# Second expert product of four of eight experts as three fp16 products, in three of four rounds

## The chip, the cores and the metric

The kernel runs on one core of one Trainium2 chip. The metric is the device time of one execution in microseconds (us); a kernel's time is the median of its runs. A separate execution was recorded by the hardware profiler, and the rows below come from it.

## The reference

The input x is 8 sequences of 512 tokens of 128 channels, fp32. It is layer-normalised to xn, and two branches are added to x and to xn:

```python
x = L0_attn_x; xn = layernorm(x)
# attention branch
q, k, v = split(rms_norm(xn) @ w_qkv.T); q = rms_norm(q); k = rms_norm(k)
w = cumsum(exp(k)); kv = cumsum(exp(k) * v)
y = sigmoid(q) * kv / (w + 1e-6)
u, g = split(y @ w_swiglu.T)
attn = xn + (u * silu(g)) @ w_out.T
# expert branch, one group for each sequence; 8 experts, 2 chosen for a token, 64 places each
probs = softmax(xn @ w_router); dispatch = one_hot(place of a token in its expert)
h = gelu(expert_in @ wi)              # 128 -> 512, for each expert
expert_out = h @ wo                   # 512 -> 128: the second expert product
ffn = sum over experts and places of expert_out * probs * dispatch
out = x + attn + ffn
```

## The kernel before, in words

The sequences are taken in four pairs n (`PAIRS` = 4, g = 0 and 1 within a pair); a pair has 8 tiles of 128 tokens. Each engine has one in-order list of steps, written out by hand: `first_round`, then `middle_round(a)` for a = 1, 2, 3, then `last_round`. In `middle_round(a)` the second half of pair b = a - 1 (cumulative sums, experts, output) is interleaved with the first half of pair a (normalisation, q, k and v, routing). The rounds are called by b below: b=0, b=1, b=2 are the three middle rounds. Engines wait for each other on semaphores at the start of a step (`wait_ge`). There are eight PSUM banks, shared by the constants in lines 150 to 159, so many waits only say that a bank was read by its last user.

TensorE (PE) products of fp32 quality are mostly made from fp16 halves: a value v is split into hi = fp16(v) and lo = fp16(v - hi), and three products hi*hi, lo*hi, hi*lo are summed (`HALVES`, line 314). That is so for `project` (q, k, v; line 380), `route` (341), `swiglu` (446) and `expert_up` (the first expert product, 512). `expert_down(n, ep)` (line 518, product at 537) is in fp32: for expert pair ep it multiplies `hid` of two experts (64 stationary columns each, one in each half of the array's columns) by `wo_sb` (128 moving columns), 2 x 4 x 2 = 16 products, each of which is two instructions in the trace. `attention_out` (552) and the transposes `turn_w`, `turn_kv`, `turn_eq` are fp32 too. `combine` (561) gathers the expert outputs, weighted and split into `eo_hi`, `eo_lo`, and adds them to the same bank.

ScalarE (ACT) makes the hi halves of the weights (`round_wi`, 692), reads `project` out of PSUM (`copy_qkv`, 704 to 707), and does exp, log, tanh and `gelu` (764, which writes `hid`). Exp and log need another function table than gelu and tanh; `load_exp_ln` (669) and `load_gelu_tanh` (673) switch. VectorE (DVE) makes lo halves (`rest_wi` 883, `y_low` 1052), the running sums (`sum_w` 996, `sum_kv` 1005), statistics of x (889, 898), `normalise_x` (907), the choice of experts (917 to 938), `count`, `slots` and `place` (965, 973, 983; `place` writes the 0/1 matrix D), `eo_high` and `eo_low` (1085, 1092) and `finish` (1101). GpSimd (POOL) does the powers (1252, 1274, 1305: `rms`), halves of xn, `add_x` (1293, res = x + xn) and `weigh_v` (1311). SyncE (SP) issues the DMAs: x loads (232), DMA transposes of xn (252) and of D (259), stores (264).

`keep_clock` (line 316) issues dummy products on PE in the first round, where it would else be idle. The step `dispatch` (467) needs D; `combine` needs the last `eo_low` and the transposed D.

Of the kernel before, what the change touches and what calls it, by code (L numbers as in the profile page):

```python
# [32 lines left out]
def layer(nc, x, w_qkv, w_swiglu, w_out, w_router, wi, wo, out):  # L33
# [13 lines left out]
    with ExitStack() as ctx:  # L47
# [31 lines left out]
        wo_sb = sb("wo_sb", [P, E, KF, H])  # L79

# [13 lines left out]
        res = sb("res", [P, PAIRS, GJ, H])  # L94
        xnT = [sb(f"xnT{g}", [P, 2, T], F16) for g in range(G)]
        qkv = [sb(f"qkv{g}", [P, J, QKV]) for g in range(G)]
        sq = [sb(f"sq{g}", [P, J, 2, H]) for g in range(G)]
# [43 lines left out]
        eo_lo = sb("eo_lo", [P, EP, G, H], F16)  # L141
        out_sb = [sb(f"out_sb{g}", [P, J, H]) for g in range(G)]
# [8 lines left out]
        LOGITS_B, POS_B, GATE_B = 4, 5, 0  # L151
        PROJ_B = ((2, 6, 0, 3), (5, 6, 1, 6))
        TW_B, TKV_B, TQ_B = (6, 5), (4, 3), (1, 6)
        U_B, V_B = (7, 2), (2, 4)
        EIN_B = ((0, 3), (7, 2))
        HID_B = (7, 2, 4, 7, 1, 3, 3, 5)
        EO_B = (5, 4, 1, 0)
        WARM_B, WARM_N = (7, 5, 4, 6, 5, 2), (3, 3, 3, 3, 2, 2)
        ACC_B = (7, 4)
# [49 lines left out]
        eo_done = sem("eo_done")  # L209
        eo_hi_ready, eo_lo_ready = sem("eo_hi_ready"), sem("eo_lo_ready")  # L210
# [15 lines left out]
        def _(sp):  # L226
# [39 lines left out]
            def first_round():  # L266
                load_x(0, 1)
                load_x(0, 0)
                load_w_in()
                load_wi()  # L270
                load_w_gate()
                transpose_x(0, 0)
                transpose_x(0, 1)
                load_wo()
                transpose_D(0)

            def middle_round(a):
                b = a - 1
                load_x(a, 0)
                load_x(a, 1)  # L280
# [19 lines left out]
        def _(pe):  # L300
# [15 lines left out]
            def keep_clock(i):  # L316
# [5 lines left out]
                if i == 5:  # L322
                    pe.wait_ge(qkv_read[0], nth(0, J, 0))
# [4 lines left out]
            def route(n):  # L328
# [4 lines left out]
                if n == 0:  # L333
                    pe.wait_ge(wT_copied, 6)
                    pe.wait_ge(wT_rest_ready, 5)
# [10 lines left out]
            def project(n, g, j):  # L346
# [3 lines left out]
                if (g, j) == (0, 0):  # L350
                    pe.wait_ge(gated_ready[0], n)
                    if n == 0:
                        pe.wait_ge(wT_copied, 3)
                        pe.wait_ge(wT_rest_ready, 3)
                elif (g, j) == (0, 1):
                    pe.wait_ge(den_ready[1], n)
# [3 lines left out]
                elif (g, j) == (0, 2):  # L360
                    pe.wait_ge(gate_copied[0], n)
                    pe.wait_ge(gate_copied[1], n)
                elif (g, j) == (0, 3):
                    if n > 0:
                        pe.wait_ge(hid_ready, nth(n - 1, E, 6))
                elif (g, j) == (1, 0):
                    if n > 0:
                        pe.wait_ge(hid_ready, nth(n - 1, E, 7))
                elif (g, j) == (1, 1):
                    pe.wait_ge(qkv_read[0], nth(n, J, 1))  # L370
                elif (g, j) == (1, 2):
                    if n == 0:
                        pe.wait_ge(wT_copied, 3)
                        pe.wait_ge(wT_rest_ready, 3)
                    if n > 0:
                        pe.wait_ge(eo_lo_ready, nth(n - 1, EP, 2))
                elif (g, j) == (1, 3):
                    pe.wait_ge(qkv_read[1], nth(n, J, 1))
# [5 lines left out]
            def positions(n):  # L384
# [3 lines left out]
                pe.wait_ge(qkv_read[1], nth(n, J, 0))  # L388
# [5 lines left out]
            def turn_w(n, g):  # L394
                pe.wait_ge(eqw_ready[g], n + 1)
                if g == 0:
                    pe.wait_ge(qkv_read[1], nth(n, J, 3))
                elif g == 1:
                    pe.wait_ge(counted_ready, n + 1)
# [4 lines left out]
            def turn_kv(n, g):  # L404
                pe.wait_ge(kv_ready[g], n + 1)
                if g == 0:
                    pe.wait_ge(out_ready[1], n)
                    if n == 0:
                        pe.wait_ge(logits_ready, n + 1)
                elif g == 1:  # L410
                    pe.wait_ge(ein_copied[0], nth(n, 2, 1))
# [14 lines left out]
            def swiglu(n, g):  # L426
# [965 lines left out]
```

## Time and profile before

| what | value |
|---|---|
| median of 3 runs | 164.59 us (164.45 to 166.67) |
| profiled execution, its own time | 164.92 us |
| its span, first to last instruction | 163.2 us |
| mean granted clock of PE, share of full | 0.969 |
| busy: PE, DVE, ACT, POOL | 147.1, 131.0, 121.4, 80.3 us |

The span is what the rows below cover; 1.7 us of the execution's time lie around it. Times in rows are microseconds from the start of the span unless they say ns. "PE" is matmul, "PEld" weight load. A busy engine is not yet a bound: what an engine waited for is another view.

### The profile page before, as it was taken

The page shows a single profiled execution, that of the slowest core. Times are in us where ns is not written, and L with a number is a line of the kernel's source. Part 1 is how long each engine was busy: PE and PEld are TensorE (multiplying, and loading weights), DVE is VectorE, ACT ScalarE, POOL GpSimd, SP SyncE. Part 2 cuts the span into 40 slices and gives each one's busy share as a digit, 9 for nine tenths or more (in the row PEclk, how much of TensorE's full clock was granted, in tenths as well). Part 3 has the DMA queues.
Part 4 walks back from the last instruction along what each step waited for, and adds up shares of the span by engine and source line. Part 5 has one row for each costly group of instructions (what it writes and reads, how often), then busy time and mean ns, then how long its engine had stood idle before and what let it go on. Part 6 is the DMA issues. An engine that isn't in the chain of part 4 may idle for free.

```text
span 163.2 us, 4964 instructions
## 1 busy us (share of the span) xinstructions
PE 147.1 (90%) x1774; PEld 110.7 (68%) x1774; DVE 131.0 (80%) x332; ACT 121.4 (74%) x363; POOL 80.3 (49%) x126
## 2 busy tenths in 40 slices
PE   3394984899998999999999999999999999999991
PEld 0122431489885687798865897997847968988790
DVE  1788739499999995989998986999989956999531
ACT  3208987999937999899539999897389999893200
POOL 5388059970792269804860869118905695000000
PEclk9999567799999999999999999999999999999999
DMA  4986892912033004970060019910520079000004
GB/s 146 269 324 129 231 286 41 215 56 84 0 63 70 0 8 105 216 197 4 0 129 4 0 47 189 252 39 0 82 50 2 4 170 218 6 4 0 4 0 129
DMA packets 36472, 15.39 MB, mean 94 GB/s; under 512 B 25440, under 2 KB 34400, under 8 KB 36448
## 3 DMA queue, kind: packets, MB, share of 16 engines
q1 hardware_dynamic: 36448, 15.08, 38.6%
q8 instruction: 14, 0.23, 0.6%
q14 instruction: 10, 0.08, 0.2%
HBM read 6.69 MB, written 2.10 MB: 54 GB/s over the span
## 4 chain that ended last, share of the span: by engine, by line
PE 61%; POOL 10%; issue 10%; DVE 8%; DMA 6%; ACT 2%; SPq 1%; POOLq 0%; DVEq 0%; ACTq 0%
PE bank L537 14%; PE bank L512 10%; PE bank L561 7%; PE bank L380 6%; DMA wi_sb<-in_L_ffn_wi_dram 6%; PE bank L467 5%; PE bank L446 5%; POOL rqk L1305 4%; PE bank L552 4%; PE bank L401 2%; PE bank L341 2%; PE bank L413 2%; PE bank L423 2%; DVE wi_lo L883 2%; POOL kv L1311 2%
## 5 line engine op out<-in xcount | busy, mean ns | idle before, releaser
L537 PE MATMUL bank<-wo_sb,hid 128*64 128x128 f32 x512 | 31.5, 276 | 0.0
L537 PEld LDWEIGHTS bank<-wo_sb,hid 128*64 128x64 f32 x512 | 27.6, 137 | 2.6 <-issue 1.4
L764 ACT ACTIVATE hid<-bank 128x512 f32<-128x512 f32 x32 | 18.8, 597 | 10.7 <-PE bank L512 9.9
L512 PE MATMUL bank<-ein_hi,wi_hi 128*128 128x128 f16 x128 | 22.9, 220 | 0.1
L380 PE MATMUL bank<-w_in,xnT 128*128 128x384 f16 x96 | 21.1, 357 | 1.9 <-issue 1.6
L512 PE MATMUL bank<-ein_lo,wi_hi 128*128 128x128 f16 x128 | 22.8, 219 | 0.0
L512 PE MATMUL bank<-ein_hi,wi_lo 128*128 128x128 f16 x128 | 22.8, 219 | 0.0
L704 ACT ACTIVATE sq<-bank 128x128 f32<-128x128 f32 x64 | 18.6, 326 | 4.3 <-PE bank L380 4.3
L722 ACT ACTIVATE eqw<-qkv,rqk 128x128 f32<-128x128 f32 x64 | 19.4, 413 | 1.1 <-POOL rqk L1305 1.1
L467 PE MATMUL bank<-D,xh 128*128 128x512 f16 x64 | 17.2, 408 | 2.1 <-DVE D L983 2.1
L1305 POOL TENSOR_TENSOR rqk<-msq,minus_half 128x8 f32<-128x8 f32 x8 | 15.5, 1939 | 0.6
L704 ACT ACTIVATION_READ_ACCUMULATOR sq<-bank 128x1 f32 x64 | 15.7, 257 | 0.0
L380 PEld LDWEIGHTS bank<-w_in,xnT 128*128 128x128 f16 x96 | 9.3, 105 | 9.3 <-issue 4.5
L996 DVE TENSOR_TENSOR_SCAN wsum<-ones,bank 128x512 f32<-128x512 f32 x8 | 9.7, 1210 | 6.7 <-PE bank L401 6.7
L561 PE MATMUL bank<-eo_hi,DT 128*128 128x128 f16 x128 | 14.7, 219 | 0.0
L561 PE MATMUL bank<-eo_lo,DT 128*128 128x128 f16 x128 | 14.7, 219 | 0.0
L512 PEld LDWEIGHTS bank<-ein_hi,wi_hi 128*128 128x128 f16 x128 | 12.5, 98 | 2.7 <-issue 1.9
L907 DVE TENSOR_SCALAR xn<-xs,mv,rstd 128x128 f32<-128x128 f32 x32 | 13.2, 486 | 1.2 <-POOL rstd L1252 1.1
L706 ACT ACTIVATE qkv<-bank 128x256 f32<-128x256 f32 x32 | 14.2, 443 | 0.0
L707 ACT ACTIVATE qkv<-bank,rms_xn 128x128 f32<-128x128 f32 x32 | 14.0, 437 | 0.0
L512 PEld LDWEIGHTS bank<-ein_hi,wi_lo 128*128 128x128 f16 x128 | 12.5, 98 | 0.6
L561 PEld LDWEIGHTS bank<-eo_hi,DT 128*128 128x128 f16 x128 | 12.5, 98 | 0.2
(112 smaller groups left out, 352.6 us busy)
## 6 DMA issues: line engine op xcount, KB each, us to landing
xs<-in_L_attn_x_dram SPq DMA_DIRECT2D x8, 256.0 KB, 3.3
wi_sb<-in_L_ffn_wi_dram SPq DMA_DIRECT2D x1, 2048.0 KB, 9.3
out_dram<-out_sb SPq DMA_DIRECT2D x8, 256.0 KB, 2.9
wq_rows<-in_L_attn_w_qkv_dram SPq DMA_DIRECT2D x1, 192.0 KB, 3.9
ws_rows<-in_L_attn_w_swiglu_dram SPq DMA_DIRECT2D x1, 128.0 KB, 8.5
xnT<-xh SPq DMA_TRANSPOSE x8, 3.1
wo_rows<-in_L_attn_w_out_dram SPq DMA_DIRECT2D x1, 64.0 KB, 8.6
DT<-D SPq DMA_TRANSPOSE x4, 7.1
```

The costliest lines, as they stand in the source:

```text
L380: mm = pe.matmul(bank[PROJ_B[g][j]][:, 0:QKV], xnT[g][:, x_half, j * P:(j + 1) * P], w_in[:, w_half], start=(i == 0), stop=(i == 2))
L467: mm = pe.matmul(bank[EIN_B[g][m]][:], xh[:, g, m, j, :], D[:, g * J + j].rearrange("p e c -> p (e c)"), start=(j == 0), stop=(j == J - 1))
L512: mm = pe.matmul(bank[HID_B[e]][:, f], (wi_hi, wi_lo)[w_half][:, e, f], (ein_hi, ein_lo)[in_half][:, e].rearrange("p g c -> p (g c)"), sta ...
L537: mm = pe.matmul(bank[EO_B[ep]][a * C:(a + 1) * C, g * H:(g + 1) * H], hid[(2 * ep + a) % 4][:, k, g, :], wo_sb[:, 2 * ep + a, k, :], star ...
L561: mm = pe.matmul(bank[ACC_B[g]][:, j * P:(j + 1) * P], DT[:, g * J + j, ep, :], half[:, ep, g, :], start=False, stop=(ep == EP - 1 and i = ...
L704: nc.scalar.activation(sq[g][:, j, i], b[:, i * H:(i + 1) * H], ACT.Square, scale=float(H) ** -0.5, accum_out=ssq[g][:, j, i:i + 1])
L706: nc.scalar.activation(qkv[g][:, j, 0:2 * H], b[:, 0:2 * H], ACT.Copy)
L707: nc.scalar.activation(qkv[g][:, j, 2 * H:], b[:, 2 * H:QKV], ACT.Copy, scale=rms_xn[:, t:t + 1]).then_inc(qkv_read[g], 1)
L722: i = nc.scalar.activation(eqw[g][:, j, m], qkv[g][:, j, m * H:(m + 1) * H], ACT.Exp, scale=rqk[g][:, j, m:m + 1])
L764: nc.scalar.activation(hid[e % 4][:].rearrange("p k g c -> p (k g c)"), bank[HID_B[e]][:], ACT.Gelu_apprx_tanh).then_inc(hid_ready, 1)
L907: i = nc.vector.tensor_scalar(xn[:, t], xs[:, t], mv[:, t, 0:1], rstd[:, t:t + 1], ALU.subtract, ALU.mult)
L1305: nc.gpsimd.tensor_tensor(rqk[g][:].rearrange("p j n -> p (j n)"), msq[g][:].rearrange("p j n -> p (j n)"), minus_half[:], ALU.pow).then_i ...
```

## The change

- From the second pair of sequences on (b = 1, 2, 3), the experts 2, 3, 6 and 7 (`DOWN16`), which are the expert pairs ep = 1 and 3, have their second product made by `expert_down16`: three fp16 products for each fp32 one, with the same 64 stationary and 128 moving columns. The pairs ep = 0 and 2, and all of b = 0, stay in fp32.
- ACT makes the hi half of `hid` (`hid_high`), DVE the lo half (`hid_low`), for four experts a round. The halves of `wo` for these experts are made once, in the middle round b=0, by `round_wo` on ACT and `rest_wo` on DVE. They lie in the room of `wi_sb`, whose halves are done by then.
- `res` (x + xn) is kept for two pairs instead of four, and `add_x` waits for the `finish` of two pairs back. `sq`, a by-product that nobody reads, is written in fp16.
- The lists of PE, ACT and DVE are written anew, b=0 gets a list of its own (`round_1`), and the PSUM banks are dealt out anew with their waits. On SP, x loads of a pair are issued g=0 first in the first round and g=1 first later. On POOL, `halves_p` goes behind `add_x`. `keep_clock` has 14 pieces of 2 dummy products (28) in place of 6 pieces (16).

```diff
-        WARM_B, WARM_N = (7, 5, 4, 6, 5, 2), (3, 3, 3, 3, 2, 2)
+        WARM_B, WARM_N = (5, 5, 1, 0, 3, 6, 6, 2, 1, 1, 2, 2, 6, 0), (2, 2, 2, 2, 2, 2, 2, 2, 2, 2, 2, 2, 2, 2)
...
+        DOWN16 = (2, 3, 6, 7)
...
+            def expert_down16(n, ep):
+                pe.wait_ge(hid_lo_ready[DOWN16.index(2 * ep)], n)
+                pe.wait_ge(hid_lo_ready[DOWN16.index(2 * ep + 1)], n)
...
+                for g in range(G):
+                    for k in range(KF):
+                        for i, (h_half, w_half) in enumerate(HALVES):
+                            for a in range(2):
+                                e = 2 * ep + a
+                                mm = pe.matmul(bank[EO_B[ep]][a * C:(a + 1) * C, g * H:(g + 1) * H],
+                                               (hid_hi, hid_lo)[h_half][ring(n, e)][:, k, g, :],
+                                               (wo_hi, wo_lo)[w_half][:, DOWN16.index(e), k, :],
...
             def middle_round(a):
                 b = a - 1
+                dispatch(b, 0, 0)
                 dispatch(b, 1, 0)
-                dispatch(b, 0, 0)
                 turn_w(b, 0)
...
+                expert_down16(b, 1)
                 expert_down(b, 2)
                 expert_up(b, 7)
...
+                project(a, 0, 3)
                 project(a, 1, 0)
                 swiglu(b, 1)
+                expert_down16(b, 3)
                 project(a, 1, 1)
-                project(a, 0, 3)
-                expert_down(b, 3)
                 project(a, 1, 2)
+                project(a, 1, 3)
                 positions(a)
                 attention_out(b, 1)
-                project(a, 1, 3)
                 combine(b, 0)
                 combine(b, 1)
...
+            def round_wo(e):
+                act.wait_ge(wo_in, 16)
+                act.wait_ge(wi_lo_ready, E)
+                nc.scalar.activation(wo_hi[:, DOWN16.index(e)], wo_sb[:, e], ACT.Copy).then_inc(wo_hi_ready, 1)
+
+            def hid_high(n, e):
+                act.wait_ge(hid_ready, nth(n, E, e))
...
+                nc.scalar.activation(hid_hi[ring(n, e)][:], hid[e % 4][:], ACT.Copy).then_inc(hid_hi_ready[DOWN16.index(e)], 1)
...
                 load_exp_ln()
                 log_den(b, 1)
-                inverse_den(b, 1)
                 load_gelu_tanh()
                 gelu(b, 4)
                 gelu(b, 5)
                 tanh_gate(b, 0)
                 gelu(b, 6)
+                hid_high(b, 6)
+                load_exp_ln()
+                inverse_den(b, 1)
+                load_gelu_tanh()
                 gelu(b, 7)
+                hid_high(b, 7)
...
+            def rest_wo(e):
+                dve.wait_ge(wo_hi_ready, RWO.index(e) + 1)
+                nc.vector.tensor_tensor(wo_lo[:, DOWN16.index(e)], wo_sb[:, e], wo_hi[:, DOWN16.index(e)],
+                                        ALU.subtract).then_inc(wo_lo_ready, 1)
+
+            def hid_low(n, e):
+                dve.wait_ge(hid_hi_ready[DOWN16.index(e)], n)
+                nc.vector.tensor_tensor(hid_lo[ring(n, e)][:], hid[e % 4][:], hid_hi[ring(n, e)][:],
+                                        ALU.subtract).then_inc(hid_lo_ready[DOWN16.index(e)], 1)
...
                 slots(0)
+                rest_wi(5)
                 place(0)
```

The new DVE list of `round_1` and of the middle rounds b=1 and b=2, cut to the steps that the prediction speaks of:

```python
# round_1
sum_w(0, 0); denominator(0, 0); sum_kv(0, 0); sum_w(0, 1); copy_gates(0); first_mix(0, 0); den_by_inverse(0, 0)
statistics(1, 1); statistics(1, 0); mean_var(1); mix(0, 0); y_high(0, 0); y_low(0, 0); normalise_x(1, 0)
...
rest_wo(7)
...
rest_wo(6); count(1); eo_high(0, 3); slots(1); eo_low(0, 3); place(1); finish(0, 0)
rest_wo(2); rest_wo(3); finish(0, 1); softmax(1)
# middle_round, b = 1, 2
sum_w(b, 0); denominator(b, 0); sum_kv(b, 0); sum_w(b, 1); den_by_inverse(b, 0); first_mix(b, 0); mix(b, 0)
y_high(b, 0); y_low(b, 0); statistics(a, 1); statistics(a, 0); mean_var(a); denominator(b, 1); copy_gates(b)
hid_low(b, 2); hid_low(b, 3); normalise_x(a, 1); normalise_x(a, 0)
...
first_mix(b, 1); den_by_inverse(b, 1); hid_low(b, 6); mix(b, 1); y_high(b, 1); hid_low(b, 7); y_low(b, 1)
copy_logits(a)
...
eo_high(b, 3); count(a); eo_low(b, 3); slots(a); place(a); finish(b, 0); softmax(a); finish(b, 1)
```

## Rows read from the trace of the kernel before

**Rows 1.** The page, busy us (share of the span) and instructions by engine.

```profile
PE 147.1 (90%) x1774; PEld 110.7 (68%) x1774; DVE 131.0 (80%) x332; ACT 121.4 (74%) x363; POOL 80.3 (49%) x126
```

**Rows 2.** Windows, cut at `sum_w(n, 0)`: length, PE, PEld, DVE, ACT, POOL busy, clock.

```profile
31.26:65.38 34.12, 33.61 (x440) 26.63 (x439) 30.66 (x79) 29.90 (x92) 20.31 (x30) 1.00 0.24 55
65.38:99.63 34.25, 33.60 (x440) 26.77 (x439) 30.84 (x79) 29.02 (x89) 18.94 (x29) 1.00 0.35 78
99.63:133.53 33.90, 33.59 (x440) 26.76 (x439) 30.75 (x79) 28.85 (x89) 18.62 (x29) 1.00 0.38 80
133.53:159.70 26.17, 26.15 (x376) 22.38 (x374) 18.90 (x35) 14.62 (x23) 3.16 (x2) 1.00 0.23 47
```

**Rows 3.** Waits of DVE in 99.6 to 133.5: total us, times, longest.

```profile
DVE wsum L996 <- PE bank L401: 1.5, 1, 1.5
DVE out_sb L1101 <- PE bank L561: 0.5, 1, 0.5
```

**Rows 4.** Timeline of DVE in round b=2: start, us, line, operation.

```profile
110.38 0.67 DVE L1052 TENSOR_TENSOR y<-y,y 128x512 f16<-128x512 f32 x1
110.96 0.42 DVE L1085 TENSOR_TENSOR eo_hi<-bank,gate 128x256 f16<-128x256 f32 x1
...
125.98 0.61 DVE L1092 SCALAR_TENSOR_TENSOR eo_lo<-bank,gate,eo_hi 128x128 f16<-128x128 f32 x2
...
126.82 0.29 DVE L973 TENSOR_TENSOR prio<-counted 128x128 f16<-128x128 f32 x1
```

**Rows 5.** Timeline of ACT and DVE in the first round, halves of wi.

```profile
12.22 2.19 ACT L692 ACTIVATE wi_hi<-wi_sb 128x512 f16<-128x512 f32 x4 [5.14 <-DMA wi_sb<-in_L_ffn_wi_dram]
...
15.84 1.28 DVE L883 TENSOR_TENSOR wi_lo<-wi_sb,wi_hi 128x512 f16<-128x512 f32 x2
```

**Rows 6.** The chain that ended last, 92 to 112: start, us, what.

```profile
92.42 0.95 PE bank L552 x8
...
93.86 3.57 PE bank L561 x64
97.43 1.73 PE bank L467 x8
...
102.63 0.78 PE bank L480 x32
...
109.71 1.90 PE bank L537 x32
```

**Rows 7.** Groups by line, ACT: operation, count, busy us, mean ns.

```profile
L673 ACT ACT_TABLE_LOAD x8 | 10.3, 1283 | 0.1
```

**Rows 8.** Groups by line, weight loads: shapes, count, busy us, mean ns.

```profile
L537 PEld LDWEIGHTS bank<-wo_sb,hid 128*64 128x64 f32 x512 | 27.6, 137 | 2.6 <-issue 1.4
L561 PEld LDWEIGHTS bank<-eo_hi,DT 128*128 128x128 f16 x128 | 12.5, 98 | 0.2
L552 PEld LDWEIGHTS bank<-w_back,s 128*128 128x128 f32 x64 | 7.7, 191 | 0.5 <-DVE s L1066 0.3 <-issue 0.2
```

**Rows 9.** Timelines of SP and DVE: x loads of two rounds, first statistics of b=0.

```profile
34.69 0.94 SPq L232 DMA_DIRECT2D xs<-in_L_attn_x_dram  x2
...
38.47 0.86 DVE L889 BATCH_NORM_STATS2 stats<-xs 128x6 f32<-128x128 f32 x4
...
68.81 1.13 SPq L232 DMA_DIRECT2D xs<-in_L_attn_x_dram  x2
```

**Rows 10.** Timelines and one window of the start; the power also in round b=2.

```profile
24.34 3.69 POOL L1305 TENSOR_TENSOR rqk<-msq,minus_half 128x8 f32<-128x8 f32 x1
...
126.22 1.65 POOL L1305 TENSOR_TENSOR rqk<-msq,minus_half 128x8 f32<-128x8 f32 x1
...
24.24 2.29 DVE L983 TENSOR_TENSOR D<-prio,slot 128x4096 f16<-128x4096 f16 x1
...
26.59 3.44 PE L467 MATMUL bank<-D,xh 128*128 128x512 f16 x8 [2.12 <-DVE D L983]
...
16.00:31.20 15.20, 11.60 (x63) 5.18 (x64) 9.09 (x24) 13.45 (x63) 8.67 (x15) 0.66 0.77 191
```

More of the change, by code:

```diff
@@ L578, in first_round, with round_1 @@
                 project(0, 0, 2)
+                project(0, 0, 3)
+                keep_clock(10)
                 project(0, 1, 1)
+                keep_clock(11)
                 project(0, 1, 2)
-                project(0, 0, 3)
+                project(0, 1, 3)
                 positions(0)
-                keep_clock(5)
-                project(0, 1, 3)
+                keep_clock(12)
+                keep_clock(13)
+            def round_1():
+                dispatch(0, 1, 0)
+                dispatch(0, 0, 0)
+                turn_w(0, 0)
+                turn_eq(0, 0)
+                dispatch(0, 0, 1)
+                turn_kv(0, 0)
+                turn_w(0, 1)
+                dispatch(0, 1, 1)
+                gates(0)
+                expert_up(0, 0)
+                expert_up(0, 1)
+                turn_eq(0, 1)
+                expert_up(0, 2)
+                expert_up(0, 3)
+                expert_down(0, 0)
+                turn_kv(0, 1)
+                expert_up(0, 4)
+                swiglu(0, 0)
+                expert_up(0, 5)
+                expert_down(0, 1)
+                expert_up(0, 6)
+                expert_down(0, 2)
+                project(1, 0, 0)
+                expert_up(0, 7)
+                project(1, 0, 1)
+                project(1, 0, 2)
+                route(1)
+                project(1, 1, 0)
+                project(1, 0, 3)
+                project(1, 1, 1)
+                swiglu(0, 1)
+                attention_out(0, 0)
+                expert_down(0, 3)
+                positions(1)
+                project(1, 1, 2)
+                attention_out(0, 1)
+                project(1, 1, 3)
+                combine(0, 0)
+                combine(0, 1)
@@ L1122, in first_round, with round_1 @@
                 slots(0)
+                rest_wi(5)
                 place(0)
                 softmax(0)
-                rest_wi(5)
                 rest_wi(6)
                 rest_wi(7)
+            def round_1():
+                sum_w(0, 0)
+                denominator(0, 0)
+                sum_kv(0, 0)
+                sum_w(0, 1)
+                copy_gates(0)
+                first_mix(0, 0)
+                den_by_inverse(0, 0)
+                statistics(1, 1)
+                statistics(1, 0)
+                mean_var(1)
+                mix(0, 0)
+                y_high(0, 0)
+                y_low(0, 0)
+                normalise_x(1, 0)
+                denominator(0, 1)
+                sum_kv(0, 1)
+                eo_high(0, 0)
+                normalise_x(1, 1)
+                gate_v(0, 0)
+                eo_high(0, 1)
+                eo_low(0, 0)
+                gate_u(0, 0)
+                den_by_inverse(0, 1)
+                first_mix(0, 1)
+                eo_low(0, 1)
+                mix(0, 1)
+                rest_wo(7)
+                y_high(0, 1)
+                y_low(0, 1)
+                copy_logits(1)
+                choose_first(1)
+                choose_second(1)
+                eo_high(0, 2)
+                gate_v(0, 1)
+                eo_low(0, 2)
+                gate_u(0, 1)
+                rest_wo(6)
+                count(1)
+                eo_high(0, 3)
+                slots(1)
+                eo_low(0, 3)
+                place(1)
+                finish(0, 0)
+                rest_wo(2)
+                rest_wo(3)
+                finish(0, 1)
+                softmax(1)
             def middle_round(a):
```

374 lines of the change are left out of this document (233 added, 141 removed).

## The prediction

> **What bounds the kernel now.** I read the busy line of the page first [rows 1]: the tensor engine (PE) is busy 90% of the span, the vector engine (DVE) 80%, the scalar engine (ACT) 74%. These are averages over unlike stages, so next comes the view of windows, cut at the starts of the three `sum_w(n, 0)` that open a round on DVE [rows 2]. The three rounds take 34.12, 34.25 and 33.90 us, the last one (to the end of the last product) 26.17. In the third, PE is busy 33.59 of 33.90 us and DVE 30.75. By that PE is the bound and DVE has 3 us to spare. The waits of DVE in the same round say otherwise [rows 3]: it waits for others twice, 1.5 us ahead of `sum_w` and 0.5 us ahead of a `finish`. The remaining 1.2 us are short gaps inside its own chains, which new work elsewhere in the list doesn't fill. Both DVE waits stand at the end of the round. From the start of `sum_w(2, 0)` at 99.63 to the end of the last `eo_low` at 126.59 (125.98 + 0.61, [rows 4]) DVE works through its list and waits for nobody. So DVE and PE are bounds together: PE in the tail, where it must do the two `combine`, two `dispatch` and `turn_w`, and DVE in the 26.96 us before that tail.
>
> The change takes work from PE and gives work to DVE and ACT. That is the heart of this forecast.
>
> **DVE, each of rounds b=1 and b=2.** Added: four `hid_low`, fp32 minus fp16 to fp16, 128x512. `y_low` has that operation and those types; it starts at 110.38 and its successor at 110.96, so one costs 0.58 us; the larger `wi_lo` pair, 1.28 us for two, gives 0.64 [rows 4, 5]. I take 0.60, four make 2.4 us. Nothing is removed from DVE. All four stand ahead of the last `eo_low`, in the stretch without a wait, and so does `count`, which moves ahead of it (0.3 us: it lay between the last `eo_low` and `slots`, which began at 126.82). So this stretch grows to 26.96 + 2.4 + 0.3 = 29.7 us.
> Behind `eo_low(b, 3)` comes the tail. PE waits for it before `combine(b, 0)`; then two `combine` take 3.57 and two `dispatch` 1.73 us [rows 6], `turn_w` with its hand-over 0.47 (97.43 + 1.73 to `sum_w` at 99.63), and with 0.3 for the hand-over ahead of `combine` the next `sum_w` starts 6.05 us behind `eo_low`. Before it was 6.94 (126.59 to 133.53), since positions, `attention_out` and a `project` still lay in between; the new PE list does them earlier, while it waits for DVE. In those 6.05 us DVE has `slots`, `place`, two `finish` and `softmax`, some 4.7 us as before, so they hide.
> A round is then 29.7 + 6.05 = 35.7 us: +1.5 on 34.25 and +1.8 on 33.90.
>
> **ACT in these rounds.** Four `hid_high` (fp32 from SBUF to fp16): four `wi_hi` of that shape took 2.19 us together [rows 5]. The inverse of the second denominator is split from its logarithm, which adds two table loads of 1.28 us [rows 7] in each of the two middle rounds. ACT was busy 28.85 us [rows 2]; with 2.2 + 2.6 it is 33.6 of 35.7 us. It fits, but with 2 us left where 5 were. The loads and the inverse between them, 3.2 us, stand between `gelu(b, 6)` and `gelu(b, 7)`, while PE does one pair in fp16, one in fp32 and `expert_up(b, 7)`, 1.4 + 1.9 + 0.7 = 4.0 us; so `gelu(b, 7)` isn't late. I cost this at nothing; without that cover it is 2.6 us a round (rival 3).
>
> **PE.** A pair product in fp32 is 32 instructions in 1.90 us, 59 ns each [rows 6], where `attention_out`, as wide in moving columns but of the full 128 stationary ones, pays 0.95 for 8, 119 ns. So the two halves of the array run side by side in the trace. In fp16 a pair is 2 x 4 x 3 x 2 = 48 instructions of 128 columns. The trace has none with 64 stationary fp16 columns. Bounds: full-width fp16 is 3.57 us for 64 [rows 6], 55.8 ns, so 48 of them one behind another are 2.7 us; `gates` issues 32 loads and products of 4 columns in 0.78 us, 24 ns each, which makes 1.17 us the floor; and the fp32 spacing, if a half-width load sets it and fp16 changes nothing, gives 48 x 59 = 2.85. I take half of the fp32 spacing, 30 ns and 1.43 us, because in the full-width rows fp16 needs 55.8 where fp32 needs 119. Six such products save 6 x 0.47 = 2.8 us of PE, of which four lie in rounds that DVE sets and are worth nothing there.
> The weight loads speak less plainly: 98 ns for 128 fp16 columns, 137 for 64 fp32 ones, 191 for 128 fp32 ones [rows 8]. The last two differ by 54 ns for 64 columns, close to the 59 ns spacing.
> The Trainium skill (page "TensorEngine Tiling (Array Packing)", section "Restrictions and Gotchas") says that column tiling and fast weight load exclude each other, and "TensorE: Matmul & The Clock Gate", section "LDWEIGHTS (loading the stationary operand)", puts a plain load at its columns divided by 1.2 ns. By that a load of 64 fp16 columns would be an estimated 53 ns, 48 of them 2.6 us, and the product slower than in fp32.
>
> **Round b=0.** No product changes; four `round_wo` on ACT (4 x 0.55) and four `rest_wo` on DVE (4 x 0.62) come in. Two of the latter stand between the two `finish`, where DVE waited, and `softmax` now behind the second: hidden in the tail. The other two lie ahead of `eo_low(0, 3)`, with `count` and `slots`: +1.9 us. `statistics(1, *)` moves ahead of `mix`, `y_high`, `y_low` and the second denominator, and all of DVE's list waits behind it. Before, it came 7.2 us into the round (31.26 to 38.47, [rows 9]); two operations of 0.6 move behind it and 0.2 of waits go, which leaves 5.8, or 36.3 by the start below. `add_x` on POOL releases the x loads, 3.7 us behind `exp_qk(0, 0)`, near 32.5; from issue on SP to use took 3.8 us before (34.69 to 38.47), so the landing is near 36.4. And from `mean_var` to `normalise_x` only 1.6 us of DVE work remain, where POOL's deviation needs 2.1. I count 0.7 for both waits. The stretch was 34.12 less a tail of 6.94, 27.2; now 27.2 + 1.9 + 0.7 = 29.8, plus 6.05: 35.8; without the waits 35.1, with a landing 1 us later 36.8. I take +1.6 on 34.12.
> In the later rounds the loads stand on SP behind `transpose_D` and `store`, and were issued at 68.81, 3.4 us into round b=1 [rows 9]; 3.8 more make 7.2, and DVE arrives at 7.2 too, since `mix`, `y_high` and `y_low` (1.5) stand ahead of it there: no wait.
>
> **The start, up to 31.26.** The chain is ACT's `copy_qkv`, then POOL's power for g=0, then `exp_qk`. That power took 3.69 us where one in a later round took 1.65 [rows 10]. It began at 24.34, just behind DVE's `place` (24.24 to 26.5); the later one began at 126.22, 0.6 us ahead of the `slots` that `place` follows, ran into `place` and stayed short. The new list puts `rest_wi(5)` ahead of `place`, and one `copy_qkv` less ahead of the power, which would begin near 23.5 and `place` near 24.9. Then the power is done near 25.2, and `exp_qk(0, 0)` starts when ACT has all its copies, near 26.4 instead of behind the power's end, 24.34 + 3.69 = 28.03. But `turn_w` also stands behind `dispatch`, which needs `place`, now 0.6 us later, near 27.1. Its 8 products took 3.44 us, against 1.73 later, the granted clock being 0.66 in 16 to 31.2 us [rows 6, 10], a mean between the levels of 1.2 and 2.4 GHz. At the slow level the start is as long as before, at the fast one 1.6 us shorter; the 28 dummy products (16 before) may lift it, and may also delay `turn_w_gate` and what follows by 0.7. Bounds -1.6 and +0.7; I take -0.8.
>
> **The last round.** DVE has waits here (18.90 busy of 26.17, [rows 2]), PE none. Two pairs save 2 x 0.47. `swiglu(3, 1)` now waits for `gelu(3, 6)`, which stands behind two table loads and two `hid_high`: about 0.4 us are lost. I take -0.6.
>
> **Edits at nothing.** `sq` in fp16 and the two-pair `res` change no shape; the new wait of `add_x` for a `finish` two pairs back is long over; `halves_p` behind `add_x` delays `gates` by 2.4 us, and `gates` is moved behind `expert_up(b, 1)`. Without that cover PE loses 0.5 us, as it may in b=0.
>
> **Sum.** -0.8 + 1.6 + 1.5 + 1.8 - 0.6 = +3.5 us. The profiled execution took 164.92 (span 163.2 and 1.7 around it), so 168.4; the median, 164.59, is 0.3 lower. I say 168.2, 0.3 above the 2% line.
>
> **Rivals.**
> 1. Slow halves. The spacing of 59 ns belongs to the half-width load. For: 54 ns in the load rows. Against: fp16 loads of full width cost half of fp32's. At 2.7 to 2.85 us each pair costs 0.8 to 0.95 more than fp32 and 1.3 more than I assume; the two middle rounds hide half of it, the last shows 2.0 or more: 171.2. The Trainium skill's rule above is this rival.
> 2. The other side: DVE's additions hide and PE's saving shows. It has its place in DVE's 26.96 us and decides if `hid_low` finds at least 2 us of waits there. Then 4 x 0.47 of PE in the middle rounds, 0.6 in the last, 0.8 at the start: 164.6 - 3.3 = 161.3. For: PE is busy 99% of a round. Against: rows 3 show no such wait.
> 3. ACT becomes the bound: in-order waits for PE don't shrink and the loads come on top, 1 us a round more than above: 170.2.
> 4. The new order gains more than I see (tail, start, no wait in b=0): about 166.0.
>
> **How the numbers follow.** Forecast 0.50 (own range 166.5 to 170.0), rival 1 0.18, rival 2 0.08, rival 3 0.11, rival 4 0.13. Two per cent, about what a measurement tells from no change, is 161.3 to 167.9. Of the forecast somewhat over half (0.28) lies above; with nine tenths of rivals 1 and 3 (0.26) that makes 0.54 slower. Rival 2 gives half of its chance, with a little of rival 4 0.05 faster. The rest, 0.41, is within. Range 165.2 to 171.7: from below rival 4 to the upper side of rival 1.
>
> **What would show it.** Right: intervals between `sum_w(n, 0)` near 35.7, DVE without waits ahead of the last `eo_low`, PE idle 2 to 3 us a round, fp16 pairs near 1.4 us. A pair of 2.5 us shows rival 1. ACT never waiting while DVE waits for `rden` shows rival 3. DVE's list as short as before in spite of 2.4 us more makes the forecast wrong.

## The result, and the profile after

The changed kernel takes 167.69 us (median of 4, 166.47 to 167.80), the kernel before 164.52 beside it (4, 163.06 to 166.67): ratio 1.0214, 95% interval 1.0137 to 1.0292. The profiled execution is the fastest of them, 166.47 us, with a span of 164.8. Its page and its windows, cut again at `sum_w(n, 0)` [rows 1, 2]:

```profile
PE 143.2 (87%) x1882; PEld 108.6 (66%) x1882; DVE 136.7 (83%) x348; ACT 133.6 (81%) x383; POOL 78.9 (48%) x126
```

```profile
29.31:65.58 36.27, 34.01 (x440) 26.86 (x439) 32.44 (x83) 31.61 (x97) 21.40 (x30) 1.00 0.31 69
65.58:101.15 35.57, 32.95 (x472) 25.99 (x471) 32.08 (x83) 33.00 (x93) 18.07 (x29) 1.00 0.35 76
101.15:135.77 34.62, 32.88 (x472) 26.00 (x471) 31.99 (x84) 33.47 (x95) 18.52 (x29) 1.00 0.36 79
135.77:161.30 25.53, 25.27 (x408) 21.65 (x406) 21.12 (x40) 16.91 (x29) 4.05 (x4) 1.00 0.22 48
```

PE lost 0.7 us of work a round in b=1 and 2, yet the rounds are longer. By stretch, us:

| stretch | before | after | predicted | measured |
|---|---|---|---|---|
| start, to 1st `sum_w(n, 0)` | 31.26 | 29.31 | -0.8 | -1.95 |
| round b=0 | 34.12 | 36.27 | +1.6 | +2.15 |
| round b=1 | 34.25 | 35.57 | +1.5 | +1.32 |
| round b=2 | 33.90 | 34.62 | +1.8 | +0.72 |
| last, to the span's end | 29.67 | 29.03 | -0.6 | -0.64 |
| sum | 163.2 | 164.8 | +3.5 | +1.6 |

The pair of profiles differs by 1.6 us, the medians by 3.2. The start alone varies by that much: in five runs below whose first round is that of the changed kernel it was 29.36 at a granted clock of 1.00, 30.80 and 30.90 at 0.94, 31.52 and 32.09 at 0.90. So the -1.95 goes with the full clock, which not every execution has. The profile of `lists_fp32` below is of a slow execution (169.78 us), but in its rounds b=1 and b=2 the clock was 1.00.

DVE in round b=2 of the changed kernel: the waits (one row answers to [rows 3]), then the timeline (start, us, operation) [rows 4]:

```profile
DVE wsum L1159 <- PE bank L415: 3.0, 2, 1.5
```

```profile
111.79 1.29 DVE L1023 TENSOR_TENSOR hid_lo<-hid,hid_hi 128x512 f16<-128x512 f32 x2
113.00 2.14 DVE L1070 TENSOR_SCALAR xn<-xs,mv,rstd 128x128 f32<-128x128 f32 x8
...
123.25 0.22 DVE L1080 COPY logits<-bank 128x64 f32<-128x64 f32 x1
...
129.16 0.60 DVE L1255 SCALAR_TENSOR_TENSOR eo_lo<-bank,gate,eo_hi 128x128 f16<-128x128 f32 x2
...
130.00 2.29 DVE L1146 TENSOR_TENSOR D<-prio,slot 128x4096 f16<-128x4096 f16 x1
...
135.77 1.22 DVE L1159 TENSOR_TENSOR_SCAN wsum<-ones,bank 128x512 f32<-128x512 f32 x1 [1.47 <-PE bank L415]
```

The same places in the kernel before, which the prediction did not need:

```profile
111.42 3.31 DVE L907 TENSOR_SCALAR xn<-xs,mv,rstd 128x128 f32<-128x128 f32 x8
...
120.76 0.23 DVE L917 COPY logits<-bank 128x64 f32<-128x64 f32 x1
...
127.15 2.29 DVE L983 TENSOR_TENSOR D<-prio,slot 128x4096 f16<-128x4096 f16 x1
```

Again DVE waits for nobody inside the round (the 3.0 are its two ends). In b=1 it waits once more than forecast, for x, by 0.9 us (0.34 before):

```profile
DVE stats L1052 <- DMA xs<-in_L_attn_x_dram: 0.9, 1, 0.9
```

Counted from the round's `sum_w` in b=2: `copy_logits` comes at 22.10 us where it came at 21.13, `place` at 28.85 (27.52), the next `sum_w` at 34.62 (33.90). So +0.97 up to the logits, +0.36 from there to `place`, -0.61 behind it. Two `hid_low` take 1.21 us (111.79 to the next instruction at 113.00), as predicted. But the eight instructions of `normalise_x` take 2.14 us instead of 3.31, which I had not seen coming.

The fp16 pair on PE, timeline (first and last rows of 48 products) and the load's group (mean ns):

```profile
79.66 0.25 PE L598 MATMUL bank<-wi_sb,hid_hi 128*64 128x128 f16 x2
79.74 0.22 PE L598 MATMUL bank<-wi_sb,hid_lo 128*64 128x128 f16 x2
...
80.97 0.22 PE L598 MATMUL bank<-wi_sb,hid_hi 128*64 128x128 f16 x2
```

```profile
L598 PEld LDWEIGHTS bank<-wi_sb,hid_hi 128*64 128x64 f16 x192 | 8.3, 110 | 1.2 <-issue 0.8
```

From 79.66 to 80.97 there are 46 products, 28.5 ns each, so a pair takes 1.37 us against 1.90 [rows 6], 0.53 less. They come two by two, one for each half of the array, a couple every 57 ns. The Trainium skill's rule that I held against this ("TensorE: Matmul & The Clock Gate", section "LDWEIGHTS (loading the stationary operand)") gave an estimate of 2.6 us; the trace has half of that, so here the two halves' loads are not paid one behind the other.

### The profile page after: what moved, and what is told of

It reads as the page before. It is cut to its first block and busy times, and to the rows that moved or that the text cites. A ratio compares the mean times of both kernels' runs of the same rounds, so it can differ in the third digit from the quotient of the medians.

```text
span 164.8 us, 5227 instructions
## 1 busy us (share of the span) xinstructions
PE 143.2 (87%) x1882; PEld 108.6 (66%) x1882; DVE 136.7 (83%) x348; ACT 133.6 (81%) x383; POOL 78.9 (48%) x126
## 5 line engine op out<-in xcount | busy, mean ns | idle before, releaser
L392 PE MATMUL bank<-w_in,xnT 128*128 128x384 f16 x96 | 18.2, 326 | 3.0 <-ACT qkv L809 1.7
L867 ACT ACTIVATE hid<-bank 128x512 f32<-128x512 f32 x32 | 18.2, 596 | 3.2 <-PE bank L525 3.0
L806 ACT ACTIVATE sq<-bank 128x128 f16<-128x128 f32 x64 | 18.4, 320 | 2.5 <-issue 1.2
L549 PE MATMUL bank<-wo_sb,hid 128*64 128x128 f32 x320 | 19.7, 275 | 0.7 <-DVE gated L1223 0.5
L549 PEld LDWEIGHTS bank<-wo_sb,hid 128*64 128x64 f32 x320 | 17.4, 137 | 2.3 <-issue 1.9
L480 PE MATMUL bank<-D,xh 128*128 128x512 f16 x64 | 15.6, 379 | 1.1 <-DVE D L1146 1.1
L392 PEld LDWEIGHTS bank<-w_in,xnT 128*128 128x128 f16 x96 | 8.3, 97 | 9.3 <-issue 4.0
L346 PE MATMUL bank<-ones 128*128 128x512 f16 x28 | 9.9, 492 | 4.1 <-POOL rank_i L1450 1.9
L1529 POOL TENSOR_TENSOR rqk<-msq,minus_half 128x8 f32<-128x8 f32 x8 | 13.1, 1641 | 0.6
```

The lines of the kernel that those rows point to most:

```text
L392: mm = pe.matmul(bank[PROJ_B[g][j]][:, 0:QKV], xnT[g][:, x_half, j * P:(j + 1) * P], w_in[:, w_half], start=(i == 0), stop=(i == 2))
L480: mm = pe.matmul(bank[EIN_B[g][m]][:], xh[:, g, m, j, :], D[:, g * J + j].rearrange("p e c -> p (e c)"), start=(j == 0), stop=(j == J - 1))
L549: mm = pe.matmul(bank[EO_B[ep]][a * C:(a + 1) * C, g * H:(g + 1) * H], hid[(2 * ep + a) % 4][:, k, g, :], wo_sb[:, 2 * ep + a, k, :], star ...
L806: nc.scalar.activation(sq[g][:, j, i], b[:, i * H:(i + 1) * H], ACT.Square, scale=float(H) ** -0.5, accum_out=ssq[g][:, j, i:i + 1])
L867: nc.scalar.activation(hid[e % 4][:].rearrange("p k g c -> p (k g c)"), bank[HID_B[e]][:], ACT.Gelu_apprx_tanh).then_inc(hid_ready, 1)
L1529: nc.gpsimd.tensor_tensor(rqk[g][:].rearrange("p j n -> p (j n)"), msq[g][:].rearrange("p j n -> p (j n)"), minus_half[:], ALU.pow).then_i ...
```

## The experiments

All rounds are cut at `sum_w(n, 0)` on DVE's timeline; "logits" is the start of `copy_logits` in round b=2, counted from that round's `sum_w`. The kernel before, beside these runs, took 164.65 (first four), 165.09 (next four) and 164.74 us (last four).

| run | median us | ratio, 95% | start | b=0 | b=1 | b=2 | last | logits |
|---|---|---|---|---|---|---|---|---|
| before | 164.52 | | 31.26 | 34.12 | 34.25 | 33.90 | 29.67 | 21.13 |
| after | 167.69 | 1.0137-1.0292 | 29.31 | 36.27 | 35.57 | 34.62 | 29.03 | 22.10 |
| lists_fp32 | 168.17 | 1.0125-1.0282 | 32.09 | 35.27 | 35.72 | 35.24 | 29.78 | 22.25 |
| no_hid_low | 166.47 | 1.0057-1.0178 | 30.80 | 35.51 | 35.35 | 34.46 | 28.88 | 21.91 |
| two_loads_less | 167.45 | 1.0117-1.0254 | 29.36 | 36.57 | 35.83 | 34.99 | 29.05 | 22.48 |
| norm_order | 169.83 | 1.0277-1.0408 | 30.90 | 35.51 | 36.56 | 35.75 | 28.98 | 23.24 |
| pe_only | 164.95 | 0.9816-0.9980 | 30.25 | 33.98 | 34.71 | 34.72 | 29.14 | 21.96 |
| dve_only | 171.68 | 1.0166-1.0385 | 30.53 | 37.61 | 36.37 | 35.80 | 29.69 | 23.05 |
| cover_up0 | 167.62 | 1.0076-1.0163 | 31.52 | 35.59 | 35.54 | 34.60 | 29.05 | 22.09 |
| before_start | 163.05 | 0.9753-0.9868 | 29.10 | 34.26 | 34.30 | 33.78 | 29.66 | 21.01 |
| warm_only | 162.92 | 0.9759-0.9938 | 29.14 | 34.17 | 34.34 | 33.78 | 29.67 | 21.03 |
| x_order | 166.69 | 1.0060-1.0152 | 29.95 | 34.78 | 35.57 | 34.50 | 29.70 | 21.73 |
| pe_early | 162.41 | 0.9741-0.9885 | 29.76 | 34.16 | 33.81 | 33.79 | 29.18 | 21.03 |
| no_y_low | 162.38 | 0.9730-0.9935 | 29.25 | 34.22 | 33.80 | 33.81 | 29.12 | 21.04 |

### Parts of the changed kernel taken away

**lists_fp32**: the new lists, but every pair in fp32, and no halves.

```diff
-                expert_down16(b, 1)
+                expert_down(b, 1)
-                hid_high(b, 2)    # and the others, hid_low, round_wo, rest_wo
```

> The changed kernel with its new lists, banks and dummy products, but every second expert product in fp32 as before: no hid_high, hid_low, round_wo, rest_wo. Theory (DVE paces the middle rounds and pays for the halves): DVE's stretch without the four hid_low is 28.6 - 2.4 = 26.2 us, PE (33.4 us of work a round) is the pace again at 33.6 to 34.2, b=0 falls to 34.8 to 35.2, the short start stays: 162.5 to 164.0, under the kernel before and 4 us under the changed one. Rival 1 (the new lists themselves cost the time, not the halves): 166 or more. Rival 2 (the fp16 product earns its 6 x 0.57 us and the loss is elsewhere): 170 to 171.

168.17 us, no faster than the changed kernel: my theory fell. With 2.4 us less on DVE the middle rounds are as long or longer. DVE's waits in b=2 say where the time went (total, times, longest; five rows of seven):

```profile
DVE wsum L1145 <- PE bank L415: 2.9, 2, 1.5
DVE xn L1056 <- POOL rstd L1447: 1.2, 1, 1.2
DVE logits L1066 <- PE bank L359: 0.6, 1, 0.6
DVE out_sb L1250 <- PE bank L576: 0.4, 1, 0.4
DVE counted L1114 <- PE bank L403: 0.3, 1, 0.3
```

The order itself holds waits for GpSimd's power and for the logits, and they were what `hid_low` filled. This run also gives PE its fp32 pairs back; the next one keeps them in fp16.

**no_hid_low**: fp16 pairs, but the low half of hid is not made.

```diff
-                hid_low(b, 2)     # all four, and in the last round
-                                               (hid_hi, hid_lo)[h_half][ring(n, e)][:, k, g, :],
+                                               (hid_hi, hid_hi)[h_half][ring(n, e)][:, k, g, :],
```

> The changed kernel without the twelve hid_low of DVE; the product that read the low half reads the high half a second time, so the low half of hid is left out of the result, and PE and ACT have the same work as in the changed kernel. Theory (DVE's 2.4 us a round set the pace): rounds b=1 and b=2 at 33.8 to 34.2 where PE and ACT (33.0 and 33.5 busy) are next, about 2.5 us less in all: 165.0 to 165.6. Rival (ACT, with hid_high and the two added table loads, is the pace): within 0.6 of the changed kernel, 167.1 to 167.8.

166.47 us lies between the two forecasts. The middle rounds lose 0.22 and 0.16 us of the 2.4 taken away. DVE's waits in b=2:

```profile
DVE wsum L1159 <- PE bank L415: 2.9, 2, 1.5
DVE xn L1070 <- POOL rstd L1465: 1.2, 1, 1.2
DVE logits L1080 <- PE bank L359: 0.5, 1, 0.5
```

`normalise_x` starts at 11.96 us into the round, where it started at 11.85 with two `hid_low` ahead of it: the first two are free. The logits are ready at 21.91, with `hid_low` DVE reaches them at 22.10. So in the changed lists a second chain, which does not run through `hid_low`, is only 0.2 us shorter than DVE's list: `mean_var`, the power on POOL, `normalise_x`, the halves on POOL, the transposes, route. I call it the x path.

Against lists_fp32, which has no `hid_low` either, the rounds with fp16 pairs are 0.37 and 0.78 us shorter. From the logits to the round's end it is 0.42 and 0.44, and DVE's wait for PE ahead of `counted` is gone. So on the new lists PE's saving is worth something, though `hid_high` on ACT comes on top here.

**two_loads_less**: the inverse of the second denominator right behind its logarithm again.

```diff
                 log_den(b, 1)
+                inverse_den(b, 1)
                 load_gelu_tanh()
...
-                load_exp_ln()
-                inverse_den(b, 1)
-                load_gelu_tanh()
```

> The changed kernel with the inverse of the second denominator back behind its logarithm in the middle rounds b=1 and b=2, so that two table loads of 1.28 us go in each. Theory (DVE paces, ACT has 2 us left): within 0.6 of the changed kernel, 167.1 to 168.0. Rival (ACT paces): 2 x 1.5 to 2.6 us less, 162.5 to 164.7.

167.45 us; the middle rounds are 0.26 and 0.37 longer, not shorter. ACT, 33.47 of 34.62 us busy, is not what holds them: rival 3 is out. What ACT does first still counts: with the inverse ahead of it, `th` comes later, and DVE waits for it by 0.3 us in b=2, which it did not before.

**norm_order**: `normalise_x(a, 0)` ahead of `(a, 1)` again.

```diff
+                normalise_x(a, 0)
                 normalise_x(a, 1)
-                normalise_x(a, 0)
```

> The changed kernel with normalise_x(a, 0) ahead of normalise_x(a, 1) again in the middle rounds b=1 and b=2, as in the kernel before. Theory (POOL's conversion of g=0, released by the first of them, slows the four products of the second: 8 took 3.31 us before and 2.14 after): 8 take 3.2 to 3.4 again, each of the two rounds is 0.8 to 1.2 us longer, 169.2 to 170.1. Rival (the products are short for another reason, such as the x loads or the neighbours in the list): 2.1 to 2.3 and within 0.6 of the changed kernel.

DVE and POOL in b=2, timelines:

```profile
114.82 3.28 DVE L1070 TENSOR_SCALAR xn<-xs,mv,rstd 128x128 f32<-128x128 f32 x8
```

```profile
116.01 0.66 POOL L1501 TENSOR_SCALAR xh<-xn 128x512 f16<-128x512 f32 x1
116.75 1.27 POOL L1506 TENSOR_TENSOR xh<-xn,xh 128x512 f16<-128x512 f32 x1
```

POOL takes group 0 first. Normalised first, it lets POOL's two wide operations run beside the second half, and the eight take 3.28 us; normalised last, they take 2.14. The rounds grow by 0.99 and 1.13: with `hid_low` in the list, DVE's work counts.

### The two bounds of the prediction, each alone on the old lists

**pe_only**

```diff
-                expert_down(b, 1)    # and (b, 3), (3, 1), (3, 3)
+                (expert_down16 if b else expert_down)(b, 1)
```

> The kernel before with its own lists, in which the pairs 1 and 3 of the second product are formed by 48 fp16 products instead of 16 of fp32 in the rounds b = 1, 2 and the last; nothing makes halves, and these products read other operands (the expert inputs and rows of the first weights), so the second product of two pairs is left out. It saves TensorE 0.57 us a pair (1.90 to 1.33), 1.14 a round, and nothing else. If TensorE sets the round, all of it comes out: 34.25 and 33.90 become about 33.1 and 32.8, the last round loses 0.6 to 1.1, the whole is 161.5 to 162.5. If VectorE's list sets the round (my prediction's reading), the rounds keep within 0.3 us and the whole is 164 to 165. Between these, 0.4 to 0.8 a round, both are bounds in turn.

**dve_only**

```diff
                 eo_high(b, 0)
+                more(0)
+                more(1)
                 normalise_x(a, 0)
...
                 y_high(b, 1)
+                more(2)
+                more(3)
                 y_low(b, 1)
```

> The kernel before with its own lists and four more subtractions of the shape of hid_low (512 elements, fp32 less fp16, constant operands, into spare tiles) on VectorE in each of the three middle rounds: two ahead of normalise_x, two behind y_high(b, 1). 4 x 0.60 = 2.4 us a round. If VectorE's list sets the round there, as my prediction had it, each of the three rounds grows by 1.8 to 2.4 us and the whole is 170 to 172. If this work falls into waits as it did in the changed kernel (0.2 us a round for the low half left out), the whole stays below 166.5.

The saving on PE brings nothing in the middle rounds, which are even 0.46 and 0.82 longer (see pe_early); the last is 0.53 shorter. The addition on DVE costs 2.12 (b=1) and 1.90 (b=2) of its 2.4 us; start and b=0 together grow by 2.76. DVE in b=2, timeline, round start 104.51:

```profile
116.17 1.28 DVE L1056 TENSOR_TENSOR spare<-wi_sb,wi_hi 128x512 f16<-128x512 f32 x2
117.37 3.31 DVE L908 TENSOR_SCALAR xn<-xs,mv,rstd 128x128 f32<-128x128 f32 x8
...
125.75 1.28 DVE L1056 TENSOR_TENSOR spare<-wi_sb,wi_hi 128x512 f16<-128x512 f32 x2
126.96 0.68 DVE L1053 TENSOR_TENSOR y<-y,y 128x512 f16<-128x512 f32 x1
127.56 0.22 DVE L918 COPY logits<-bank 128x64 f32<-128x64 f32 x1
```

On the old list there is no wait to fill. `normalise_x` starts 1.07 us later than before (12.86 for 11.79), the logits are read 1.92 later. That half of the prediction's reading stands.

**cover_up0**: PE's wait in the changed kernel filled with work.

```diff
                 dispatch(b, 1, 1)
+                turn_eq(b, 1)
                 expert_up(b, 0)
...
                 expert_up(b, 4)
-                turn_eq(b, 1)
```

> The changed kernel with turn_eq(b, 1) moved on TensorE from behind expert_up(b, 4) to ahead of expert_up(b, 0) in the rounds b = 1 and 2, so that four transposes (about 0.5 us) lie where expert_up(b, 0) waits 0.8 us for the copy of dispatch(b, 1, 1). If waits on TensorE's own list pace the rounds, b = 1 and 2 lose 0.4 to 0.7 us each, and the whole is about 1 us below the changed kernel's 167.7. If VectorE and the x path pace them, nothing is gained (within 0.3 us a round).

The rounds are 35.54 and 34.60, the changed kernel's 35.57 and 34.62: nothing. The wait ahead of `expert_up(b, 0)` fell from 0.8 to 0.4 us in b=2, and one of 0.5 for DVE came in further on. That wait of PE is not the pace.

### The chain beside them

**pe_early**

```diff
+                if a < PAIRS - 1:
+                    load_x(a + 1, 0)
+                    load_x(a + 1, 1)
                 transpose_D(a)
```

> before_start with the fp16 products of pe_only in the pairs 1 and 3 (their operands are others, so the second product of these two pairs is left out), and with the loads of the next x on SyncE issued ahead of the transpose of D instead of behind it and the store, 1 to 1.7 us earlier. If the growth of the rounds in pe_only (34.71 and 34.72 against 34.25 and 33.90) came from x landing late (0.8 us of wait at the statistics), the rounds are those of before_start here, 34.3 and 33.8, and only the last round is 0.5 shorter: 162.4 to 163. If the saved 1.14 us of TensorE are worth something once x is early, 161 or below. If the growth has another cause, 163.7 or above.

162.41 us, as the first theory has it: b=2 is 33.79 with PE busy for 32.80, in before_start 33.78 with PE busy for 33.40. So the two pairs in fp16 are worth 0.0 there. The growth in pe_only was x landing late, a wait of 0.8 us in each round; why it landed later there, though issued 3.4 us into b=2 as in before_start, is open. In b=1 before_start waits 0.4 us for x; here that wait is gone and the round is 0.5 below its 34.30. The early load was not run without the fp16 pairs.

**no_y_low**

```diff
-                y_low(b, 0)    # and (b, 1), (3, 0), (3, 1)
```

> pe_early without y_low: the low half of the mixed values is not made (the gate product reads the high half twice), so VectorE has 2 x 0.60 = 1.2 us less in each middle round, and TensorE 1.14 less by the fp16 pairs. If VectorE and TensorE were the bounds and nothing else, each round is 1.0 to 1.2 us shorter than in pe_early, and the whole 3.5 to 4.5 us less. If the x path is a third chain of the same length (the power of the variance stands right ahead of normalise_x, the logits right ahead of copy_logits), VectorE waits there for what it saved, and the rounds are less than 0.5 us shorter, the whole within 1.5 us of pe_early; the waits show as rstd and logits in VectorE's list.

Windows of b=2 in pe_early and in no_y_low (columns as above), and DVE's waits in the latter:

```profile
97.73:131.52 33.79, 32.80 (x472) 26.06 (x471) 30.71 (x79) 28.83 (x89) 18.68 (x29) 1.00 0.43 85
```

```profile
97.27:131.08 33.81, 32.79 (x472) 26.07 (x471) 29.45 (x78) 28.83 (x89) 18.68 (x29) 1.00 0.43 85
```

```profile
DVE wsum L1027 <- PE bank L407: 3.0, 2, 1.5
DVE logits L948 <- PE bank L347: 0.8, 1, 0.8
DVE xn L938 <- POOL rstd L1275: 0.6, 1, 0.6
```

DVE is busy 29.45 us where it is 30.73 in before_start, PE 32.79 for 33.40, and the round is the same to 0.03. DVE waits 0.6 for the power and 0.8 for the logits, which come at 21.04 as ever. POOL's last wide operation and route, in the same round, have the two transposes of xn between them (3.0 us from issue to landing):

```profile
113.16 1.16 POOL L1308 TENSOR_TENSOR xh<-xn,xh 128x512 f16<-128x512 f32 x1
```

```profile
117.53 0.74 PE L347 MATMUL bank<-w_router,xnT 128*128 128x8 f16 x24 [0.39 <-issue]
```

Route starts 3.21 us behind the end of that operation; in b=2 of before_start, pe_early, x_order and the changed kernel it is 3.21 or 3.22 too. So route waits for xn (the profile gives its 0.39 us of idle time no releaser), and the x path is a third chain, of the same length as DVE's list. In the table the round b=2 is the logits plus 12.75 to 12.77 us in all eight runs on the old lists, and plus 12.51 to 12.55 in those on the new lists with fp16 pairs (12.99 in lists_fp32): what delays the logits delays the round by as much.

**x_order**

```diff
-                normalise_x(a, 0)
                 normalise_x(a, 1)
+                normalise_x(a, 0)
```

> before_start with the two halves of normalise_x exchanged in the middle rounds ((a, 1) ahead of (a, 0), as in the changed kernel), and nothing else. The eight instructions fall from 3.3 to 2.15 us, since GpSimd, which takes group 0 first, starts only behind both. If VectorE's work alone sets the round, each middle round loses 1.0 to 1.1 us and the whole is about 160. If the x path (normalise, GpSimd's halves, the transposes, projection and route, the choice of slots) is as long as VectorE's list, the logits come 0.5 to 1.0 us later, VectorE waits for them by what it has gained, and each round is 0 to 0.6 us longer: 163.0 to 164.8.

```profile
112.08 2.17 DVE L913 TENSOR_SCALAR xn<-xs,mv,rstd 128x128 f32<-128x128 f32 x8
115.01 0.69 DVE L1066 SCALAR_TENSOR_TENSOR gated<-th,bank 128x512 f32<-128x512 f32 x1 [0.76 <-ACT th L755]
...
122.03 0.23 DVE L923 COPY logits<-bank 128x64 f32<-128x64 f32 x1 [0.53 <-PE bank L343]
```

Timeline of DVE in b=2. The eight lose 1.1 us, and DVE waits instead, 0.76 for ACT's `th` and 0.53 for the logits: POOL's first half starts behind both groups, its last ends 0.71 later, the logits come 0.72 later than in before_start, and the round is 0.72 longer. Round b=1 grows by 1.27, with the logits 1.26 later, and b=0 by 0.52; the start, which the edit does not touch, was 0.85 later. With that, 166.69 lies above both forecasts: the way of the second theory, but more than its 0 to 0.6 a round.

### The start

**before_start** and **warm_only**: the kernel before with more clock-keeping products, the first also with `rest_wi(5)` ahead of `place(0)`. (They have 29 of these for 16, so 13 more; the expectations say 11.)

```diff
-                place(0)             # before_start alone
-                softmax(0)
                 rest_wi(5)
+                place(0)
+                softmax(0)
...
-        WARM_B, WARM_N = (7, 5, 4, 6, 5, 2), (3, 3, 3, 3, 2, 2)
+        WARM_B, WARM_N = (7, 5, 4, 6, 5, 2, 3, 3, 2, 2), (3, 4, 4, 4, 4, 2, 2, 2, 2, 2)
```

> The kernel before with two pieces of the changed kernel's start: rest_wi(5) ahead of place(0) on VectorE, and 11 more clock-keeping products on TensorE in the first round. The power beside place falls from 3.69 to under 2 us and the eight dispatches from 3.44 to 1.7 to 1.9 at the full clock; the start, 31.26, loses 1 to 2 us and the rounds keep their lengths: 162.7 to 163.8 in all. If the first round's transfers set its end, the start stays within 0.4 us and the whole at 164.3 to 165.

> The kernel before with the 11 added clock-keeping products of before_start alone; rest_wi(5) stays behind place(0) and softmax(0). If the clock is the gain of the start, the eight dispatches take 1.7 to 1.9 us here too, the start is 29.0 to 29.9 and the whole is within 0.7 us of before_start's 163.05, with as little spread. If moving rest_wi(5) away (so that place and the power do not run side by side) was it, the power takes about 3.7 us again, the start stays at 30.5 or later, and the whole is 164 to 165.

163.05 and 162.92 us: the products alone do it. Start of warm_only, timelines of POOL, DVE and PE [rows 10], then its window:

```profile
23.31 1.65 POOL L1311 TENSOR_TENSOR rqk<-msq,minus_half 128x8 f32<-128x8 f32 x1
```

```profile
24.13 2.29 DVE L989 TENSOR_TENSOR D<-prio,slot 128x4096 f16<-128x4096 f16 x1
```

```profile
26.48 1.90 PE L469 MATMUL bank<-D,xh 128*128 128x512 f16 x8 [1.25 <-DVE D L989]
```

```profile
16.00:29.14 13.14, 9.29 (x71) 4.93 (x72) 9.10 (x25) 13.14 (x63) 6.80 (x14) 1.00 0.72 189
```

The granted clock is 1.00 where it was 0.66, the eight dispatches take 1.90 for 3.44 us, the start 29.14 for 31.26, and the rounds are untouched. The power is short although `place` is where it was; it begins 0.82 us ahead of `place`, where it began 0.10 behind it. These two beat both kernels of the study, with four runs each inside 0.5 us.

## Why the prediction came out

The direction and the total held: 168.2 forecast, 167.69 measured. The working behind them held in part, and that the total is so near is partly luck: the terms of the profile add up to +1.6 for +3.5, and the rest of the median's +3.2 lies in executions that no profile shows.

- **Price of the pieces.** `hid_low` at 0.60 and the tail behind the last `eo_low` at 6.05 (135.77 less 129.76, 6.01) were right (the parts of that tail add up to 6.07); the fp16 pair at 1.43 took 1.37. Rivals 1 and 3 are out by the pair's time and by two_loads_less.
- **DVE's stretch in b=2.** 29.7 us were forecast, 28.61 measured (101.15 to 129.76). The term that was mis-sized is `normalise_x`: I let its move to (a, 1), (a, 0) pass at nothing, and it took 1.17 us off, by ending the overlap with POOL's wide copies (shown by norm_order, 3.28 for 2.14). With it the ledger closes: 2.4 less 1.17 less 0.33 for an `eo_high` moved behind the logits is 0.9, and the logits are 0.97 later.
- **"DVE and PE are bounds together."** The step that failed. That PE's saving is worth nothing in the middle rounds was right on the old lists (pe_early); on the new ones, without `hid_low`, it was worth 0.37 and 0.78 (no_hid_low against lists_fp32). But PE is not what stands beside DVE ahead of the logits. It is the x path: 1.3 us less on DVE and 0.6 less on PE leave the round at 33.8 (no_y_low). I read a DVE list without waits as one whose length is the round's; it shows that more work costs (dve_only, +1.9 to +2.1), not that less pays.
- **Whose cost it is.** I put the middle rounds' growth on `hid_low`. Leaving it out returns 0.2 us, since the exchanged `normalise_x` alone delays the logits by 0.7 (x_order). In the changed kernel the two causes lie side by side, and taking away either one alone (no_hid_low, norm_order) gives 0.2 us or makes it worse; a run without both was not made. Rival 2 was nearer to this than its 0.08: the waits for `hid_low` exist, but the new order makes them.
- **Round b=1.** +1.32 is nearly the +1.5, but by two misses against each other: the shorter `normalise_x`, and 0.9 us of wait for x where I had worked out that x and DVE arrive together.
- **Round b=0.** +2.15 for +1.6 (its own sum, 35.85, makes +1.7). On these lists b=0 is longer behind a short start: 36.27 and 36.57 behind 29.3 and 29.4, 35.51 to 35.59 behind 30.8 to 31.5. Without the work for wo it is 35.27 behind 32.09 (lists_fp32), so most of the growth is the order's and some 0.3 the work for wo; what a short start adds, some 0.7, was not traced to a cause. Start and b=0 together end at 65.58, 0.2 behind the kernel before, where +0.8 was forecast, and at 65.93 to 67.11 in the four other runs with this work.
- **The start.** -1.95 for -0.8, with the clock at 1.00, beyond the favourable of my two bounds, and partly by luck: with the same 28 dummy products the clock fell behind 25 us in four of the five other runs, and their starts are -0.46 to +0.83. The mechanism that I gave half of the weight, `rest_wi` moved ahead of `place`, was not needed in the kernel before (warm_only); dummy products were enough there.
- **The last round** came as forecast, -0.64 for -0.6: PE has 0.88 us less to do and 0.24 more of waits.

## What to carry to other kernels

Ask of a stretch without waits not only what it costs to add work, but what stands ready behind it: follow the input that its last consumer needs (here the logits) back through every engine, and compare that chain's length with the list's. Relieving an engine gains nothing until every such chain is as short, and work put into a wait that a new order has opened looks free only beside that order. Clock-keeping products at the start, priced by the granted clock ahead of the first long products, gave 1.8 us here (162.92 for 164.74) where the change lost 3.2.

## What was not expected of the hardware

- VectorE's eight `tensor_scalar` of 128x128 took 2.14 to 2.17 us alone and 3.28 to 3.31 us when two wide GpSimd operations (128x512, fp32 to fp16) ran beside the second half; GpSimd's 128x8 operations beside them did no harm (2.14 with four of them alongside). In norm_order two instructions carry it, 0.65 us beside a GpSimd operation of 0.66 and 1.18 beside one of 1.27, where the median is 0.34. The Trainium skill ("GPSIMD Engine Reference", section "8. Key points") says that GpSimd shares its SBUF interfaces with VectorE, and that VectorE's instructions in a 2-port mode or with two SBUF inputs contend for them; the trace agrees for the wide operations, though no run shows which of the two cases `tensor_scalar` is.
- The kernel before ends its first round at a granted clock of 0.66 between 16 and 31.2 us; 13 more products of 512 columns kept it at 1.00 in the profiles of all five runs that have them, where 12 more, dealt out otherwise, did so in two of six. The 13 (warm_only) also drew the spread of four runs from 3.6 us (163.06 to 166.67) to 0.3 (162.77 to 163.07).
- The loads of x, issued 3.4 us into round b=2 in both, were waited for by 0.8 us at the statistics in one kernel (pe_only) and not in another (before_start).
